# Graph network kernel: edge ranking with ten chains of counts, masks lane by lane, and a scatter ring of three

**Trace summary.** The page is one execution under the profiler, slowest core; times in us unless marked ns, Lnnn a source line. Parts: engine busy times, 40 slices in busy tenths (PEclk is TensorE's granted clock), DMA queues, the critical chain, the costliest instruction groups (busy, mean ns, idle before and its releaser), DMA issues.

```text
span 10245.4 us, 192442 instructions
## 1 busy us (share of the span) xinstructions
PE 6680.8 (65%) x46640; PEld 5876.7 (57%) x46640; DVE 6375.3 (62%) x14391; ACT 3617.9 (35%) x10119; POOL 5070.3 (49%) x4833
## 2 busy tenths in 40 slices
PE   7899999900079997665566654566537566556655
PEld 6688889900069997554445554455524555445555
DVE  8899994300066665555776656666568666666656
ACT  0133330000058886333681116911139411581111
POOL 0037778877744444774017750077600477117750
PEclk5555555555589999777898877988759888898886
DMA  9987775566579998675597764977819877997770
GB/s 386 389 242 187 184 185 127 122 158 161 149 257 324 325 323 256 194 194 120 222 365 218 220 163 185 381 217 216 189 37 395 278 215 214 283 364 218 221 164 13
DMA packets 1567390, 2320.64 MB, mean 227 GB/s; under 512 B 974516, under 2 KB 1046056, under 8 KB 1567320
## 3 DMA queue, kind: packets, MB, share of 16 engines
q1 hardware_dynamic: 1227608, 1356.73, 39.1%
q0 software_dynamic: 292608, 911.36, 32.3%
q10 hardware_dynamic: 47104, 51.75, 2.2%
HBM read 1328.55 MB, written 986.78 MB: 226 GB/s over the span
## 4 chain that ended last, share of the span: by engine, by line
POOL 29%; issue 21%; DMA 16%; PE 14%; ACT 6%; SPq 6%; DVE 5%; ACTq 2%; DVEq 0%; POOLq 0%
POOL by_src L588 16%; POOL ring L659 8%; DMA ring<-gathered,gidx 8%; PE ps L767 6%; SPq L414 5%; POOL ring L643 4%; DMA gathered<-ring 3%; ACT ring L1085 3%; DMA rows<-by_src,gidx 3%; PE ps L845 3%; ACT hring L1095 2%; DMA frows<-by_src 2%; PE ps L760 2%; PE ps L868 1%; ACTq L377 1%
## 5 line engine op out<-in xcount | busy, mean ns | idle before, releaser
L659 POOL DMA_INDIRECT ring<-gathered,gidx x2176 | 2296.4, 1055 | 2859.3 <-DMA gathered<-ring 2124.7
L588 POOL DMA_INDIRECT by_src<-prow,ppos x1562 | 1714.5, 1098 | 1113.8 <-DMA ppos<-pos 638.1
L997 ACT COPY gidx<-move 128x4 int32 (+1 forms) x816 | 158.5, 197 | 3723.6 <-DMA ring<-gathered,gidx 2401.8
L1389 DVE TENSOR_REDUCE red<-ps 128x256 f32<-128x768 f32 x680 | 650.2, 956 | 1139.8 <-PE ps L845 936.6
L1468 DVE CAST ring<-ps 128x384 bf16<-128x384 f32 x2176 | 1124.4, 553 | 331.5 <-PE ps L760 276.6
L760 PE MATMUL ps<-hring,oht_g 128*128 128x192 bf16 x8704 | 936.1, 247 | 552.3 <-DVE ring L1468 167.4
L1085 ACT CAST ring<-ps 128x384 bf16<-128x384 f32 x2176 | 1132.6, 522 | 11.1 <-PE ps L760 11.0
L760 PEld LDWEIGHTS ps<-hring,oht_g 128*128 128x128 fp8e4 x8704 | 657.1, 97 | 831.3 <-issue 800.2
L767 PE MATMUL ps<-frows,hring 128*128 128x193 f32 x4352 | 1016.5, 387 | 151.8 <-DMA frows<-by_src 103.9
L728 PE MATMUL ps<-snap,oht_e 98*128 98x98 f32 x3130 | 1056.3, 441 | 0.0
L767 PEld LDWEIGHTS ps<-frows,hring 128*128 128x128 f32 x4352 | 888.2, 233 | 173.1 <-issue 114.0
(11 more groups left out here) (226 smaller groups left out, 12957.0 us busy)
## 6 DMA issues: line engine op xcount, KB each, us to landing
gathered<-ring SPq DMA_DIRECT2D x544, 768.0 KB, 5.9
by_src<-zeros SPq DMA_DIRECT2D x34, 6272.0 KB, 46.1
frows<-by_src SPq DMA_DIRECT2D x544, 392.0 KB, 3.9
oht_g<-oht SPq DMA_DIRECT2D x544, 256.0 KB, 5.9
gathered<-got SPq DMA_DIRECT2D x136, 776.0 KB
prow<-in_edge_attr_n SPq DMA_DIRECT2D x284, 352.0 KB
bc<-tidrow ACTq DMA_DIRECT2D x313, 160.0 KB
prow<-in_edge_attr SPq DMA_DIRECT2D x142, 352.0 KB
```

Source lines behind the costliest of these rows:

```text
L588: pool.indirect_dma_start(out=table, out_offset=bass.IndirectOffsetOnAxis(ap=ppos[:, s, j:j + 1], axis=0), in_=prow[:, s, j, :], in_offset ...
L659: pool.indirect_dma_start(out=ring[:, c, :], out_offset=None, in_=gb, in_offset=offsets(g, c % 4)).then_inc(q.got[c], 16)
L1389: return dve.tensor_reduce(red[:, u, :, 0:D], sums_of(bank)[:, :, 0:HW].rearrange("p b (a d) -> p b d a", d=D), AX.X, ALU.add)
```

**Timings so far.**

- median of three runs: 10244.92 us (10240.98 to 10256.75)
- profiled execution, its own time: 10247.22 us
- its span in the trace: 10245.4 us
- PE busy: 6680.8 us (65%)
- DVE busy: 6375.3 us (62%)
- POOL busy: 5070.3 us (49%)
- ACT busy: 3617.9 us (35%)
- DMA, mean: 227 GB/s

**Task.**

```python
# first network, three layers of this form
neigh_mean = segment_sum(h[dst], src, num_segments=n) * inv_deg[:, None]
out = elu(h @ Wg + deg_pos[:, None] * (neigh_mean @ Wl + h @ Ws) + b)
...
# second network: edge features gathered by src
neighbor_emb = concat([x[node_j], ef, et]) @ W1.T + b1
neighbors_sum = relu(segment_sum(neighbor_emb, node_i))
source_node_vec = segment_sum(concat([x[node_i], stf]), node_i) / cnt
out = concat([neighbors_sum, source_node_vec]) @ W2.T + b2
x = layernorm(x + out)
```

**Patch.**

- Ranking keeps two counters of five chains each, ten chains of counts. A step adds to its counter, one lane to each chain, and ScalarE copies the whole counter (98 x 490) once a step, to one of three `snap` buffers. Each chain begins with the sum of the chains ahead of it, made on VectorE after the histogram.
- The mask of a lane is one `scalar_tensor_tensor` (is_equal, then mult by `upper_bf`), in place of one `is_equal` and one `mult` for all five lanes.
- The ring of `prow` and `ppos` has three buffers in place of four; the loads of SyncE are written out for each of the 142 batches, and places are loaded as soon as the ranking has reached them.
- `cmp` of the moves has four buffers in place of two.

```diff
-RING = 4
+RING = 3
+CHAINS = 2
+        counters = [ps[0:T, bank, 0:LANES * T] for bank in (0, 4)]
...
-            def load(s, use, first=False):
-                if not first:
-                    sp.wait_ge(s_pout[s], use * (PB * 16))
-                sp.nop(nofuse=True)
-                cols = bass.ds((RING * use + s) * PB, PB)
+            def load(m):
+                s = m % RING
+                if m >= RING:
+                    sp.wait_ge(s_pout[s], m // RING * (PB * 16))
+                cols = slice(m * PB, (m + 1) * PB)
...
+            def places(m):
+                s = m % RING
+                sp.wait_ge(s_pos, -(-(m + 1) * PB // LANES))
+                sp.dma_start(ppos[:, s, :], pos[:, m * PB:(m + 1) * PB]).then_inc(s_plod[s], 16)
...
-            for s in range(RING):
-                load(s, 0, True)
-            sp.wait_ge(s_pos, AHEAD)
-            for s in range(RING):
-                places(s, 0)
-            with sp.Fori(1, STEPS // AHEAD) as i:
...
+            for m in range(RING):
+                load(m)
+            for m in range(PBATCHES):
+                if m >= RING:
+                    load(m)
+                places(m)
...
+            def counted(u, v, first=False):
+                for l in range(LANES):
+                    mm = pe.matmul(counters[u][:, l * T:(l + 1) * T], ohi[:, v, :, l], ohj[:, v, :, l], start=first and l == 0,
+                                   stop=False, skip_group_check=True)
+                return mm
...
                 pe.wait_ge(s_roh, n + 1)
+                pe.wait_ge(s_snap, n + 1)
+                counted(u % CHAINS, v).then_inc(s_upd, 1)
                 if not first:
                     pe.wait_ge(s_sel, n - 2)
                 for l in range(LANES):
-                    g = n * LANES + l
-                    pe.wait_ge(s_snap, g + 1)
-                    pe.matmul(ps[0:T, 0, 0:T], ohi[:, v, :, l], ohj[:, v, :, l], start=False, stop=False,
-                              skip_group_check=True).then_inc(s_upd, 1)
                     where = ps[:, 1 + v, l * T:(l + 1) * T]
-                    pe.matmul(where, oht_e[0:T, v, l * P:(l + 1) * P], snap[0:T, (u * LANES + l) % 2, :], start=True,
-                              stop=False, skip_group_check=True).then_inc(s_look, 1)
+                    pe.matmul(where, oht_e[0:T, v, l * P:(l + 1) * P], snap[0:T, v, l * T:(l + 1) * T], start=True,
+                              stop=False, skip_group_check=True)
                     mm = pe.matmul(where, mask[:, v, l, :], ohj[:, v, :, l], start=False, stop=True,
                                    skip_group_check=True)
...
-                for l in range(LANES):
-                    g = n * LANES + l
-                    act.wait_ge(s_upd, g + 1)
-                    if not first or u * LANES + l > 1:
-                        act.wait_ge(s_look, g - 1)
-                    act.copy(snap[0:T, (u * LANES + l) % 2, :], ps[0:T, 0, 0:T]).then_inc(s_snap, 1)
+                act.wait_ge(s_upd, n + 1)
+                if not first:
+                    act.wait_ge(s_t, n - 2)
+                act.copy(snap[0:T, u % 3, :], counters[u % CHAINS]).then_inc(s_snap, 1)
...
+            for r in range(CHAINS * LANES):
+                to = before_of(r + 1) if r + 1 < CHAINS * LANES else first_row[0:T, :]
+                chain(dve, dve.tensor_tensor(to, before_of(r), count_of(r), ALU.add))
...
-                dve.tensor_tensor(mask[:, u], bc[:, u, :].rearrange("p (l q) -> p l q", q=P),
-                                  tid["s"][:, bass.ds(n * LANES, LANES)].unsqueeze(2).to_broadcast([P, LANES, P]),
-                                  ALU.is_equal).then_inc(s_same, 1)
                 bins_of(ohi[:, u], "s", n)
                 bins_of(ohj[:, u], "d", n)
                 dve.tensor_scalar(oht_e[0:T, u, :], bc[0:T, u, :], iota_part[0:T, 0:1], None, ALU.is_equal)
-                dve.wait_ge(s_same, n + 1)
-                dve.tensor_tensor(mask[:, u], mask[:, u], upper_bf[:, :].unsqueeze(1).to_broadcast([P, LANES, P]),
-                                  ALU.mult).then_inc(s_roh, 1)
+                for l in range(LANES):
+                    ins = dve.scalar_tensor_tensor(mask[:, u, l, :], bc[:, u, l * P:(l + 1) * P],
+                                                   tid_f[:, bass.ds(n * LANES + l, 1)], upper_bf[:, :],
+                                                   ALU.is_equal, ALU.mult)
+                ins.then_inc(s_roh, 1)
...
-                        dve.wait_ge(s_mv, j + ((k - 1) * NG - 1))
+                        dve.wait_ge(s_mv, j + ((k - 1) * NG - 3))
```

More of the change, by code:

```diff
@@ L47 @@
 PBATCHES = COLS // PB
-RING = 4
-USES = PBATCHES // RING
+RING = 3
 EF, ET, STF, ONE, LS, LD, ROW = 0, D, 2 * D, 3 * D, 3 * D + 1, 3 * D + 2, 3 * D + 4
@@ L63 @@
 CLEAR = 16
+CHAINS = 2
 NT = 7
 NGROUPS = T // NT
-assert STEPS % 6 == 1 and PBATCHES % RING == 2 and COLS % PB == 0 and NB % (2 * TURN) == 0 and T % NT == 0
+assert STEPS % 6 == 1 and PBATCHES % RING == 1 and COLS % PB == 0 and NB % (2 * TURN) == 0 and T % NT == 0
 assert NB % CLEAR == 0 and STEPS * LANES <= KEYC
@@ L150, in build @@
         mask = sb_early("mask", [P, 3, LANES, P], BF16)
-        snap = sb_early("snap", [P, 2, T])
-        prod = sb_early("prod", [P, 2, LANES, T])
+        snap = sb_early("snap", [P, 3, LANES * T])
+        prod = sb_early("prod", [P, CHAINS, LANES, T])
+        before = prod
         cc_i = sb_early("cc_i", [P, T], I32)
@@ L158, in build @@
         step_to = {k: sb_early(f"step_to{k}", [P, T + 1]) for k in (1, 2)}
-        rinit = sb_early("rinit", [P, T])
+        first_row = sb_early("first_row", [P, T])
         col = {k: sb_early(f"col{k}", [P, 8]) for k in (1, 2)}
@@ L165, in build @@
         steps = {k: sb_early(f"steps{k}", [P, NB]) for k in (1, 2)}
-        cmp = sb_early("cmp", [P, 2, 4, P])
+        cmp = sb_early("cmp", [P, 4, 4, P])
         movef = sb_early("movef", [P, NB])
@@ L239, in build @@
         s_roh = sem("s_roh")
-        s_same = sem("s_same")
         s_upd = sem("s_upd")
         s_snap = sem("s_snap")
-        s_look = sem("s_look")
         s_t = sem("s_t")
@@ L425, in load @@
                 sp.dma_start(prow[:, s, :, ONE:ROW], meta[:, cols, :]).then_inc(s_plod[s], 16)
-            def places(s, use):
-                sp.dma_start(ppos[:, s, :], pos[:, bass.ds((RING * use + s) * PB, PB)]).then_inc(s_plod[s], 16)
-            AHEAD = -(-RING * PB // LANES)
+            def places(m):
+                s = m % RING
+                sp.wait_ge(s_pos, -(-(m + 1) * PB // LANES))
+                sp.dma_start(ppos[:, s, :], pos[:, m * PB:(m + 1) * PB]).then_inc(s_plod[s], 16)
@@ L444, in _ @@
-            sp.wait_ge(s_pos, STEPS)
[L445 to L454, removed]
@@ L455, in _ @@
-            sp.dma_start(prow[0:REST, 2, 0, ONE:ROW], meta[0:REST, COLS, :]).then_inc(s_prest, 16)
-            sp.dma_start(ppos[0:REST, 2, 0:1], pos[0:REST, COLS:COLS + 1]).then_inc(s_prest, 16)
+            for m in range(RING):
[4 more added lines that the diff above has]
+                places(m)
+            after = PBATCHES % RING
+            sp.wait_ge(s_pout[after], PBATCHES // RING * (PB * 16))
+            for f, c in ((ef, EF), (et, ET), (stf, STF)):
+                sp.dma_start(prow[0:REST, after, 0, c:c + D], f[P * COLS:E, :]).then_inc(s_prest, 16)
@@ L458, in _ @@
+            sp.dma_start(prow[0:REST, after, 0, ONE:ROW], meta[0:REST, COLS, :]).then_inc(s_prest, 16)
+            sp.wait_ge(s_pos, STEPS)
+            sp.dma_start(ppos[0:REST, after, 0:1], pos[0:REST, COLS:COLS + 1]).then_inc(s_prest, 16)
             sp.wait_ge(s_hpad, 1)
@@ L594, in _ @@
                 scatter(s, 0)
-            with pool.Fori(1, USES) as i:
+            with pool.Fori(1, PBATCHES // RING) as i:
                 for s in range(RING):
                     scatter(s, i)
-            for s in range(2):
-                scatter(s, USES)
+            scatter(0, PBATCHES // RING)
+            after = PBATCHES % RING
             pool.wait_ge(s_prest, 80)
@@ L602, in _ @@
             pool.indirect_dma_start(
-                out=table, out_offset=bass.IndirectOffsetOnAxis(ap=ppos[0:REST, 2, 0:1], axis=0),
-                in_=prow[0:REST, 2, 0, :], in_offset=None).then_inc(s_prout, 16)
+                out=table, out_offset=bass.IndirectOffsetOnAxis(ap=ppos[0:REST, after, 0:1], axis=0),
+                in_=prow[0:REST, after, 0, :], in_offset=None).then_inc(s_prout, 16)
             def offsets(g, c):
@@ L678, in _ @@
                 mm.then_inc(s_keyt, 1)
+            def counted(u, v, first=False):
[3 more added lines that the diff above has]
+                return mm
             def histogram(j, u, first=False):
                 pe.wait_ge(s_hoh, j + 1)
-                for l in range(LANES):
-                    mm = pe.matmul(ps[0:T, 0, 0:T], ohi[:, u, :, l], ohj[:, u, :, l], start=first and l == 0,
-                                   stop=False, skip_group_check=True)
```

(35 more changed lines are left out.)

**Forecast.** The prediction took GpSimd's issue of scatter DMAs to bound the kernel from 640 to 2,829 us. Start 8 plus pace 30 made 38 us, less a little for uncertain phase: 10,210 us, range 10,165 to 10,260.

**After the run.** Change in run time: +2.2%.

| | before | changed |
|---|---|---|
| median | 10249.03 us (8 runs) | 10479.54 us (8 runs, 10457.01 to 10493.38) |
| profiled execution, its span | 10245.4 us | 10485.6 us |
| POOL busy | 5070.3 us | 5320.8 us |
| DVE busy | 6375.3 us | 6443.4 us |
| ACT busy | 3617.9 us | 3417.7 us |

The changed kernel takes 1.0222 times as long (95% interval 1.021 to 1.0233): 230 us more. ScalarE gained 200 us of rest, as the single copy a step should give, and the kernel gained nothing by it. GpSimd was busy 250 us longer. The slices of the page after (256 us before, 262 us here) show where: the stretch in which only POOL works is one slice longer.

A forecast was written before the change was run, and what follows sets the result against it.

The forecast's parts named there:

- What bounds the kernel there: From 640 to 2,829 us GpSimd's issue of 1,562 scatter DMAs sets the time; ranking and moves end some 800 us earlier.
- The start: First places of the scatter are issued behind three loads, not four (626.56 in place of 634.33 us): 8 us less.
- The ring of three: Three buffers for the scatter's places still leave two batches, 28 us, for one load.
- The pace: Scatter beside the ranking: five short masks cut the mean wait some 0.05 us for each of 620 DMAs, 30 us.
- The rival that was named: GpSimd can't slip between five masks: one run of 1.1 to 1.5 us, 10,280 to 10,330 us; chance of slower 0.13.
- the formula for a DMA that arrives at a random moment: Mean scatter wait beside ranking: sum of blockers' d squared over 7.5 (step 3.75 us); 0.17 us before, near 0.15 measured.
- The cost of one mask: Each new mask instruction of 128 columns on VectorE, scaled from 544 and 640 columns, takes about 0.3 us.

**Why the prediction was wrong.**

The prediction was 10,210 us, 38 us faster; the kernel took 10,480 us, 230 us slower. The main cause is the new masks: five scalar_tensor_tensor instructions without a gap on VectorE hold up an indirect DMA of the scatter on GpSimd for 1.39 us, in every ranking step beside the scatter, and the scatter sets the end. With only the masks put back the kernel took 10,246 us; with only the masks changed in the kernel before it took 10,511 us.

- **What bounds the kernel there: right.** The prediction said that from 640 to 2,829 us only GpSimd's scatter sets the end, and that a shorter ranking step, one copy of counts and more buffers for the moves are off the path. After the change ScalarE was busy 200 us less and the end did not come nearer. With the masks put back the ranking step is 600/159 = 3.77 us, against 600/158 = 3.80 us before: TensorE was busy 597 of 600 us there and VectorE 576 us, so one copy in place of five on ScalarE hardly shortened the ranking.
- **The start, 8 us earlier behind three loads in place of four: right.** The first places were issued at 625.86 us in place of 634.38, and the first scatter DMA started at 629.8 us in place of 639.6. With the masks put back the ratio to before is 0.9978 (0.9968 to 0.9987), some 19 us between the medians. In the profiled runs of these two the start is 8.5 us earlier and the last scatter DMA 13 us; where the rest of the gain lies is not shown.
- **The ring of three leaves enough time: right.** With VectorE idle a scatter DMA took 1.26 us with three buffers as with four, and in the changed kernel only the first scatter DMA waited for its places.
- **The pace, 30 us less because five short instructions block for less than one long one: wrong, and this is the step that failed.** It counted each mask as a blocker of its own, which supposes that GpSimd gets in between two of them, as it did between the mask and the one-hots of the kernel before. It did not: a scatter DMA that began 0.13 us before the masks took 2.35 us in place of 0.96 us, 1.39 us more, just their whole length. With a wait behind each mask, which leaves 0.20 us free, a DMA waited for one mask at most (1.13 and 1.15 us where it began with one), and most DMAs arrived in a gap or near a mask's end. The scatter ran at 1.27 us a DMA, and the kernel took 10,145 us.
- **The rival that was named, all five as one block, had the right cause and too small a price:** 10,280 to 10,330 us. It used the formula for a DMA that arrives at a random moment, the sum of d squared over twice the step. That formula gave 0.17 us for the kernel before, near the 0.15 us measured, since there 16 DMAs fell on six steps at many different moments. (They came back in a pattern too: from 900 to 1,500 us four in five stood within 0.02 us of the same place six steps later. So the agreement with an average over random moments is in part luck.) In the changed kernel the arrival isn't random. Once a DMA has waited for the end of the masks, it and the next take 2 x (0.96 + 0.30) = 2.52 us; the ranking step of 3.91 us less the masks' 1.39 us is 2.52 us as well. So GpSimd comes back each time as the masks begin, and pays all of them: 1.39 us on every second DMA, 0.69 us on the mean, where the prediction's formula gives at most 0.35. A useless reduce of 0.41 us on VectorE made the step 4.26 us, the arrival fell 0.75 us or more into the masks, three DMAs fitted in a step, and the kernel took 10,271 us, 208 us less than without the reduce.
- **The cost of one mask, about 0.3 us scaled from longer instructions: near, but not by its working.** Scaled by columns, 725 ns for 544 and 0.81 us for 640 give 0.17 and 0.16 us for 128; a line through both gives 0.36 us, and the prediction doesn't say how it came to 0.3. One measured 0.345 us, and five took 1.39 us, within the 1.1 to 1.5 us that the rival allowed.

The sum, in the profiled runs: the scatter's 1,562 DMAs were busy 1,952 us against 1,715 us, 237 us more. Of this 229 us are waiting beside the ranking (0.69 us x 471 DMAs = 325 us, against 0.154 us x 621 = 96 us). The earlier start takes back 10 us, and 13 us more lie behind the scatter (7,427 us from its last DMA to the end, against 7,414 us), in stages whose code the change leaves alone. Together 240 us, the difference of the two profiled spans; between the medians it is 230 us.

On the wait as such, the Trainium skill, SBUF — State Buffer, "SBUF: two separate sides", says that VectorE and GpSimd share one pair of ports as an exclusive lock, held for the full instruction, by an instruction with two SBUF inputs only against GpSimd work that reads SBUF. The traces agree on who waits: masks, one-hots and `cmp` (1.40 us for a DMA in place of 0.96), with two SBUF inputs each, delayed the scatter DMA, which reads its places from SBUF; the reduce, and `prod`, whose other input is in PSUM, did not (of 105 DMAs beside `prod` in the kernel before, from 900 to 1,500 us, none was late). On how long, the measurement decides: without a gap the wait was five instructions, not one. The lock itself is in no trace; what is shown is that the wait grows with the masks' run and that a gap ends it.

Open is why GpSimd got in between instructions of the kernel before that also follow each other without a gap, the mask of 640 columns and the two one-hots of 490, but not among the five of 128 columns. These are lines of the kernel before:

```profile
1309.63 0.96 POOL L588 DMA_INDIRECT by_src<-prow,ppos  x1 [0.30 <-issue]
1309.68 0.82 DVE L1312 TENSOR_TENSOR mask<-bc,tid_s 128x640 bf16<-128x640 bf16 x1
...
1314.28 0.46 DVE L1235 TENSOR_TENSOR ohi<-tid_s,bin_lane 128x490 bf16<-128x490 bf16 x1
...
1318.02 0.46 DVE L1235 TENSOR_TENSOR ohi<-tid_s,bin_lane 128x490 bf16<-128x490 bf16 x1
1318.36 1.07 POOL L588 DMA_INDIRECT by_src<-prow,ppos  x1 [0.30 <-issue]
1318.39 0.47 DVE L1235 TENSOR_TENSOR ohj<-tid_d,bin_lane 128x490 bf16<-128x490 bf16 x1
```

In the changed kernel the late DMA ended 0.83 us after the last mask (1305.70 and 1304.87). By that measure a DMA that began at 1313.62 and took 1.57 us, beside a mask from 1313.55 to 1314.36, went on just when that mask ended, though the first one-hot had begun at 1314.28; and the one at 1318.36 went on at 1318.60, 0.12 us after the first one-hot had ended, with the second running to 1318.86. Length of the instruction, its kind and the layout of the operands differ, and none was varied alone.

**What to carry to other kernels.**

Where GpSimd's indirect DMAs set the time, count VectorE's instructions with two SBUF inputs as part of GpSimd's load, and look in the trace whether a run of them without a gap counts as one (five of 128 columns did, a mask of 640 and one-hots of 490 did not); a short wait between them can be worth more than the VectorE time it costs (here 1.2 us more a step, and 335 us less for the kernel). Don't average such a wait over random arrivals before comparing the two periods: a loop that waits for another one can fall into step with it, as here, and a small change of either length can move every arrival (0.41 us more a step took the wait of the late DMA from 1.39 us to 0.52). And ask first which engine's pace sets the end: here the single copy of counts saved ScalarE 200 us and the kernel none.

**What was not expected of the hardware.**

- Five VectorE instructions of 128 columns, 0.345 us each and without a gap, held a GpSimd indirect DMA for 1.39 us; with 0.20 us between them, for one mask at most (0.17 and 0.19 us where it began with one, about 0.02 us where it came near a mask's end).
- A DMA begun 0.13 us ahead of the five masks lost their whole length; one begun 0.05 us ahead of the single 0.81 us mask of the kernel before lost nothing (0.96 us). What decides between the two was not tried.
- GpSimd and VectorE stayed in step for the whole ranking of the changed kernel, and adding 0.41 us of VectorE work a step took 0.53 us off the mean DMA (1.95 to 1.42 us).
